# Gated cross-attention and a mixture of 32 experts: seven weight slots with one piece rounded behind each block, and x1 stored as the initial sums

## The diff under test

The sums table 0 is initialised with x1 and its shared part, by GpSimd's queue as soon as the four tiles of a batch are complete; table 1 still gets zeros. x1 is then no longer needed after `mix`, and its buffer belongs to that stage alone; `finish` adds the two tables and nothing else. The weights have seven slots instead of six. The pieces are split at other places: the first piece of the third expert is split ahead of the first block, and then one piece follows behind every block, where before a window's blocks were followed by none, one, two and one. The raw buffers and the amount of loads stay as they are.

```diff
-W_SLOTS = 6
+W_SLOTS = 7
...
 # mix
+        x1 = sb("m_rows", [P, NT, DIM])
...
                             pool.wait_ge(s["y_done"], t + 1)
-                            for rows in sums_scr:
-                                pool.dma_start(rows[bass.ds(t * P, P), :], zeros[:]).then_inc(s["rows_cleared"], 16)
+                            pool.dma_start(sums_scr[1][bass.ds(t * P, P), :], zeros[:]).then_inc(s["rows_cleared"], 16)
...
+                        if before and c == 3:
+                            for j in range(TILES):
+                                at = TILES * (b - 1) + j
+                                pool.wait_ge(s["s_added"], at + 1)
+                                pool.dma_start(sums_scr[0][bass.ds(at * P, P), :], x1[:, bass.ds(at, 1), :].rearrange("p o d -> p (o d)")) \
+                                    .then_inc(s["rows_cleared"], 16)
...
 # experts
-        SPLITS = {1: (0,), 2: (1, 2), 3: (3,)}
...
                         if u >= W_SLOTS:
-                            act.wait_ge(y_done, WINDOW * (u - 2))
+                            act.wait_ge(y_done, WINDOW * (u - 3))
...
                 for i in range(2):
                     high_x(i, i)
+                split_high(2, 0)
                 for s in range(BLOCKS + 2):
                     body(s, s % DEEP, s // DEEP)
-                    if s // WINDOW + 2 < EXPERTS:
-                        for c in SPLITS.get(s % WINDOW, ()):
-                            split_high(s // WINDOW + 2, c)
+                    u, c = (s + 1) // WINDOW + 2, (s + 1) % WINDOW
+                    if u < EXPERTS:
+                        split_high(u, c)
... (split_low on VectorE in the same way)
 # finish
-                    wait(sp, both_done, t - DEEP + 1)
+                    wait(sp, total_done, t - DEEP + 1)
...
-                    dve.tensor_tensor(both[i][:], sums[0][i][:], sums[1][i][:], ALU.add).then_inc(both_done, 1)
-                    dve.wait_ge(both_done, t + 1)
-                    dve.tensor_tensor(total[:, bass.ds(t, 1), :].rearrange("p o d -> p (o d)"), both[i][:],
-                                      x1[:, bass.ds(t, 1), :].rearrange("p o d -> p (o d)"), ALU.add) \
+                    dve.tensor_tensor(total[:, bass.ds(t, 1), :].rearrange("p o d -> p (o d)"), sums[0][i][:], sums[1][i][:], ALU.add) \
                         .then_inc(total_done, 1)
```

More of the change, by code:

```diff
@@ L794, in _, with mix @@
                 iterations(pe, body)
-def mix(nc, sem, a_scr, x, wout, bout, g_xattn, g_ffn, ws1, ws2, wr, br, x1, xn_scr, sums_scr, chosen, ident):
+def mix(nc, sem, a_scr, x, wout, bout, g_xattn, g_ffn, ws1, ws2, wr, br, xn_scr, sums_scr, chosen, ident):
     with ExitStack() as es:
@@ L1586, in _ @@
                     low_x(i, i)
+                split_low(2, 0)
                 for s in range(BLOCKS + 2):
                     body(s, s % DEEP, s // DEEP)
-                    if s // WINDOW + 2 < EXPERTS:
-                        for c in SPLITS.get(s % WINDOW, ()):
-                            split_low(s // WINDOW + 2, c)
+                    u, c = (s + 1) // WINDOW + 2, (s + 1) % WINDOW
+                    if u < EXPERTS:
+                        split_low(u, c)
             @block.tensor
@@ L1643, in _, with finish @@
                 steps(pe, body)
-def finish(nc, sem, sums_scr, x1, out):
+def finish(nc, sem, sums_scr, out):
     DEEP = 4
@@ L1651, in ring @@
             return [es.enter_context(nc.sbuf_tensor(f"o_{name}{i}", [P, DIM], F32)) for i in range(DEEP)]
-        sums, both, total = [ring("even"), ring("odd")], ring("both"), es.enter_context(nc.sbuf_tensor("o_total", [P, NT, DIM], F32))
-        both_done, total_done = sem("o_both_done"), sem("o_total_done")
+        sums, total = [ring("even"), ring("odd")], es.enter_context(nc.sbuf_tensor("o_total", [P, NT, DIM], F32))
+        total_done = sem("o_total_done")
         sums_in, stored = [sem(f"o_sums_in{i}") for i in range(DEEP)], sem("o_stored")
@@ L1740, in program @@
         nc.all_engine_barrier()
-        x1 = es.enter_context(nc.sbuf_tensor("x1", [P, NT, DIM], F32))
         chosen = es.enter_context(nc.sbuf_tensor("chosen", [P, NT, EXPERTS], F32))
@@ L1746, in program @@
         mix(nc, sem, a_scr, x, L0_xattn_Wout, L0_xattn_bout, g_xattn, g_ffn, L0_ffn_Ws1, L0_ffn_Ws2, L0_ffn_Wr,
-            L0_ffn_br, x1, xn_scr, sums_scr, chosen, ident)
+            L0_ffn_br, xn_scr, sums_scr, chosen, ident)
         row_token, row_sum = (es.enter_context(nc.sbuf_tensor(n, [P, BLOCKS], mybir.dt.int32)) for n in ("row_token", "row_sum"))
@@ L1757, in program @@
         experts(nc, sem, wt_scr, w_raw, w_in, xn_rows, xg, x_in, sums_scr, row_token, row_sum, block_plan, block_expert, expert_at, ident)
-        finish(nc, sem, sums_scr, x1, out)
+        finish(nc, sem, sums_scr, out)
 _INS = ["x", "ctx_1024", "fside_BxSx2_0", "g_xattn", "g_ffn", "L0_xattn_Wq", "L0_xattn_Wkv", "L0_xattn_Wout", "L0_xattn_bout",
```

## The computation

```python
x = x + tanh(g_xattn) * (attention(layernorm(x), ctx, rope) @ Wout + bout)      # this is x1, 2048 tokens x 512
xf = layernorm(x)
s = sigmoid(xf @ Wr.T + br)                      # 32 experts in 8 groups
idx = top 6 of the best 4 groups                 # per token
w = s[idx] / sum(s[idx]) * 2.5
moe = sum over e:  gate[:, e] * (square(relu(xf @ W1[e].T)) @ W2[e].T)          # W1[e] 256 x 512, W2[e] 512 x 256
shared = square(relu(xf @ Ws1.T)) @ Ws2.T        # 512 wide
return x + tanh(g_ffn) * (shared + moe)
```

## Where the time went without the edit

| | |
|---|---|
| time of three runs, median | 1588.36 us |
| profiled execution, its own time | 1587.89 us |
| its span | 1586.2 us |
| mean granted TensorE clock | 0.912 |
| TensorE matmuls busy | 1315.7 us (83%) |
| VectorE busy | 970.1 us (61%) |
| ScalarE busy | 715.6 us (45%) |
| GpSimd busy | 537.3 us (34%) |
| idle TensorE at the first matmul of an expert block | 96.8 us |
| moved from and to HBM | 171 GB/s over the span |

### Profiler output for the unedited kernel

How to read it: one execution, slowest core, us unless ns; L and a number is a source line. 1 busy time by engine, 2 the same in 40 slices (tenths; PEclk the granted TensorE clock), 3 DMA queues, 4 the chain that set the end, 5 groups by cost and what they waited for, 6 DMA issues and landing times. The chain is left out here.

```text
span 1586.2 us, 26894 instructions
## 1 busy us (share of the span) xinstructions
PE 1315.7 (83%) x7520; PEld 941.2 (59%) x7521; DVE 970.1 (61%) x1886; ACT 715.6 (45%) x1280; POOL 537.3 (34%) x460
## 2 busy tenths in 40 slices
PE   5997999999999999589995448888878888888770
PEld 4785444444444444367773437777777777777760
DVE  5874677777777775366557954555555555555535
ACT  3332377777777778322220014444444444444420
POOL 2332121222222211221111014556555556655640
PEclk9998599999999999799998778999999899989995
DMA  5778778988999984453310135778778777777768
GB/s 191 204 202 223 190 189 230 212 213 226 218 211 222 217 222 126 148 177 122 113 68 20 54 100 140 168 165 176 173 170 185 177 171 170 170 162 172 149 97 318
DMA packets 177163, 272.09 MB, mean 172 GB/s; under 512 B 38048, under 2 KB 105632, under 8 KB 168896
## 3 DMA queue, kind: packets, MB, share of 16 engines
q1 hardware_dynamic: 142112, 184.70, 42.1%
q0 software_dynamic: 32672, 82.33, 26.0%
q10 hardware_dynamic: 2304, 4.20, 0.7%
HBM read 160.79 MB, written 109.84 MB: 171 GB/s over the span
## 5 line engine op out<-in xcount | busy, mean ns | idle before, releaser
L672 DVE TENSOR_REDUCE a_tops<-a_top_ps 128x1 f32<-128x512 f32 x512 | 329.5, 685 | 130.0 <-PE a_top_ps L733 130.0
L1507 POOL DMA_INDIRECT sums_scr<-e_y,row_sum x128 | 218.7, 1709 | 227.9 <-DVE e_y L1574 218.9
L626 ACT ACTIVATE a_probs<-a_logit_ps 128x1024 f32<-128x1024 f32 x256 | 257.5, 1023 | 72.1 <-PE a_logit_ps L743 70.8
L1605 PE MATMUL e_h_ps<-e_w_hi,e_xT_lo 128*128 x512 | 157.1, 307 | 96.8 <-DVE e_w_lo L1579 85.9
L733 PE MATMUL a_top_ps<-k_op,q_op 48*128 48x512 f32 x512 | 188.1, 524 | 3.1 <-DVE a_tops L672 3.1
L1528 ACT ACTIVATE e_relu<-e_h_ps 128x256 f32<-128x256 f32 x128 | 49.2, 384 | 301.7 <-PE e_h_ps L1607 301.7
L1605 PEld LDWEIGHTS e_h_ps<-e_w_hi,e_xT_lo 128*128 128x128 f32 x512 | 105.5, 206 | 114.3 <-issue 110.0
L1567 DVE TENSOR_TENSOR e_hT_lo<-e_turn_h,e_hT_hi 128x256 fp32r<-128x256 f32 x128 | 54.1, 422 | 187.8 <-ACT e_hT_hi L1535 187.8
L596 POOL TENSOR_TENSOR a_less_hi<-a_minus,a_one 4x512 fp32r<-4x512 f32 x32 | 33.0, 1030 | 360.8 <-ACT a_minus L632 360.8
L1607 PE MATMUL e_h_ps<-e_w_lo,e_xT_hi 128*128 x512 | 153.7, 300 | 0.0
L1606 PE MATMUL e_h_ps<-e_w_hi,e_xT_hi 128*128 x512 | 153.1, 299 | 0.0
(11 more groups left out here) (303 smaller groups left out, 2585.1 us busy)
## 6 DMA issues: line engine op xcount, KB each, us to landing
wt_scr<-a_w_turned SPq DMA_DIRECT2D x32, 1024.0 KB, 4.2
w_raw<-wt_scr SPq DMA_DIRECT2D x32, 1024.0 KB, 8.2
w_raw<-in_L_ffn_W SPq DMA_DIRECT2D x32, 512.0 KB, 4.7
a_w_raw<-in_L_ffn_W SPq DMA_DIRECT2D x32, 512.0 KB, 4.6
q_op<-qT_scr SPq DMA_DIRECT2D x192, 64.0 KB, 4.4
k_op<-kT_scr SPq DMA_DIRECT2D x192, 64.0 KB, 4.6
sums_scr<-m_zeros POOLq DMA_DIRECT2D x34, 256.0 KB, 2.6
p_x<-in_x SPq DMA_DIRECT2D x4, 1024.0 KB, 11.9
```

The lines of the kernel that those rows point to most:

```text
L626: act.activation(probs[s % 2][:, 2 * slot:2 * slot + 2, :].rearrange("p j q -> p (j q)"), logit_ps[slot][:], ACT.Exp, scale=1.0 / math.sqr ...
L672: dve.reduce_max(tops[i][:, head, c:c + 1], top_ps[odd][:], AX.X).then_inc(top_found, 1)
L1507: pool.indirect_dma_start(out=sums_scr[b % 2], out_offset=bass.IndirectOffsetOnAxis(ap=row_sum[:, b:b + 1], axis=0), in_=y[b % DEEP][:], i ...
L1605: pe.matmul(out, lo, w_high_part, start=first, stop=False)
```

## On the chip

Faster: a run takes 3.1% less time than it did.

The kernel takes 1536.65 us, the median of four runs (1530.59 to 1544.7), against 1586.01 us before. The ratio is 0.9694, 95% interval 0.9642 to 0.9745: 49 us faster, where 92 were forecast (from 1588 to 1496), and outside the range that was given. The profiled execution is the fastest of the four (1530.59 us).

A forecast was written before the change was run, and what follows sets the result against it. The expert stage was taken as TensorE-bound within windows, then limited by DMA engines at a share of 0.92. Sum: 1588 + 3 - 88 - 4, about 1499, given as 1496 us, range 1458 to 1532.

The forecast's parts named there:

- the wait for the last piece of weights: Expert stage: TensorE's 3.07 us wait at the next window's first matmul, 85.9 us in all, nearly all of it to go.
- The stretches at a lower clock after some of these waits: Expert stage: matmuls run slower after some waits, the next block taking 4.98 us; this was to go with the waits.
- the gain in the expert stage: Expert stage: some 88 us less than now, 494 us against some 582; up to 138 us if TensorE alone bound it.
- a share of 0.92: Expert stage: DMA engines, busy for 0.77 of 590 us, would reach 0.92 with 454 us of transfers unchanged, giving 494 us.
- scattered sums, gathers or the weight loads: Expert stage: one of these becomes the new wait once the stage takes 494 us; no separate size given.
- stretches without a stall: Expert stage before the change: these were said to show no wait of blocks on gathers or scattered sums.
- The two small terms: Outside the expert stage: about 2.6 us more at the end of mixing, 2 to 6 us less in the last stage.
- The store of the last rows of x1: End of mixing: the last x1 tile's store must land before the stage ends, about 2.6 us more.
- the second addition: Last stage: 0.69 us, and 0.15 us ahead of it, leave each tile's cycle; 2 to 6 us less, less if transfer-bound.
- The strongest way to a slower kernel: Expert stage: denser transfers delay gathers or scattered sums, 0.8 us a block beyond 4.6, about 1690 us; chance of slower 0.02.

## Afterwards

### Why the prediction was wrong

**That the change makes the kernel faster by taking away the wait for the last piece of weights was right, and this is the main cause of the measured 49 us.** Before, TensorE waited 85.9 us in 28 windows for that piece; after, in none. With the pieces put back to their old places and all the rest of the change kept, the kernel took 1591.37 us beside 1588.64 of before, and the waits were back (89.1 us, 29 times). The new places need the seventh slot, which brings nothing by itself. The stretches at a lower clock after some of these waits (a mean of 0.66 from 1228 to 1232 us, between its levels of 1.2 and 2.4 GHz, after TensorE had stood still for 3.07 us) became rarer too: the mean granted clock from 1000 to 1400 us rose from 0.92 to 0.97.

**The prediction put the gain in the expert stage at 88 us, between 138 (TensorE alone, 3.47 us a block) and nothing, from the share of the DMA engines. This step failed.** It took 454 us of transfers, let them be packed to a share of 0.92, and had 494 us; measured were 59.3 us of gain, a stage of 520.3 us, at a share of 0.84 from 1000 to 1400 us. The limit was not how much the engines can move. With four tables of sums instead of two, so that a sum waits for the one four blocks back, the same bytes and the same loads, the stage took 456.0 us and the kernel 1471.9 us, at a share of 0.93 in that stretch (the last stage adds only two of the four tables, so this kernel measures and is of no other use); with the loads cut into four and spread, the share reached 0.98. Nor are the 454 us a fixed amount: over the stage with four tables, 957 to 1413 us, the share was 0.90, which is 410 us for the same transfers. A share of busy time said neither where the limit lay nor how far it was.

**What took the gain back is the wait for a slow landing, in most windows of four blocks.** GpSimd issues for each block a scattered sum and, behind it, the gather for eight blocks later. A sum waits until the sum two blocks earlier has landed, since both go to the same table. A landing takes 5 to 6 us, but up to 10.4 beside a weight load of 1 MB, and there is one such load in every four blocks. GpSimd then stood still, 25 times in 32 windows for 93.0 us in all; pairs of sum and gather cost it 3.2 us, so behind a wait of some 4 us it could hardly catch up on TensorE's 3.47 us a block, and the gathers behind came too late: TensorE waited 43.7 us for them. With four tables TensorE's waits for gathers were 1.4 us. The stage is 64 us shorter there; beside the 43.7 us, the matmuls are faster: 0.148 us of busy time for each from 1000 to 1400 us, at a mean clock of 1.00, against 0.156 at 0.97, which for some 3060 of them is an estimated 25 us. With two tables and only a quarter of each weight load moved, the stage took 451.9 us and the kernel 1469.3 us. The prediction named "scattered sums, gathers or the weight loads" as the new wait, without a price. It read from stretches without a stall that there was no such wait, but after each of them came the wait for the weights, and GpSimd waited for y instead (218.9 us) and only once for a landing. The price could be read before: the longest landing of a scattered sum was 10.3 us already, against 6.9 for two blocks.

The wait as such is there for the result. The Trainium skill (DMA: Bandwidth & Descriptors, Rules for kernel authors) says that an accumulating DMA beside another access of the same bytes can lose a write, and that one has to wait for the earlier DMA's semaphore. No run here shows a lost sum.

**Why the weight load delays the sums.** Bytes in a burst and large packets both count: the same 1 MB issued at once in packets of 2 KB instead of 8 gave 1490.0 us, and two halves in large packets, two blocks apart, gave 1493.3 us, against 1536.65; both together (four pieces of 256 KB in packets of 2 KB, one behind each block) 1476.4 us. The Trainium skill (DMA: Bandwidth & Descriptors, Queues, rings and completion order) says that each DMA engine takes turns between the queues that have work, and drains a whole packet of one before it goes to the next. By that rule smaller packets give the scattered sums their turn sooner; the 47 us of the run with small packets in one burst agree with it, without showing the turns themselves.

**The two small terms were off by their sizes.** The store of the last rows of x1 was to lengthen the mixing stage by 2.6 us, the landing of a store. From the last addition to the next stage it is 7.5 us instead of 0.36. The landing of that store was sized well (2.3 us), but two terms were left out. Two stores of zeros now stand behind it in GpSimd's queue, and the later one lands at 863.6, 4.2 us after the addition; before the change both had landed by 842.4. Only then does GpSimd's drain at the end of the stage begin, 2.84 us, which used to run unseen while TensorE still worked. The last stage was to be 2 to 6 us shorter by the second addition; it is 0.9 us shorter (from the last block's relu to the end 54.1 instead of 55.0), because VectorE now idles 0.6 to 1.7 us a tile for the loads. With the pieces at their old places these terms and all the rest make 2.7 us (0.6 to 7).

**The strongest way to a slower kernel named the right mechanism** (denser transfers delay gathers and sums). Its cost was 0.8 us on each block beyond the mean of before, 4.6; measured was a mean of 4.10 us (520.3 over the 127 steps from the first block to the last), 0.6 us above TensorE's 3.47 and 0.5 below the mean of before.

The sum of the profiled execution: 59.3 us less in the expert stage, 7 more at the end of mixing, 1 more until the first block, 1 less in the last stage, and 5 us less ahead of all that, which the change doesn't touch (the last batch's shared part began at 849.74 and at 844.43, and most of that difference stood already where mixing begins): 57.3 us. The median of four runs has 49.

### What to carry to other kernels

Before a stall is removed, look at what else happens once per period inside it: here a landing of 10 us sat behind the wait for the weights and took back half of what the stage could gain (it gained 59 us, and 124 where no sum had to wait for the slow landing) as soon as that wait was gone. For a chain "issue, wait for the landing two issues back", compare the longest landing under load with two periods, not the median, and not the share of busy DMA engines. A large load that only has to arrive some blocks later can be cut into smaller ones and spread over the blocks, so that it stands less in the way of latency-bound transfers: that alone made this kernel 60 us faster again, at the same bytes. And before a store is moved to the end of a stage, look at what its queue still has to do behind it: here two more stores and a drain of 2.84 us came into the open.

### What was not expected of the hardware

- The busy share of the DMA engines rose to 0.98 over 400 us (215 GB/s) in the kernel with the spread quarter loads, without holding TensorE up (393.6 of 400 us busy). In the changed kernel 0.84 was reached while the kernel waited for landings.
- A scattered sum of a block lands in 4.6 us at the least, 5.2 in the median of before, and 10.3 to 10.4 under a 1 MB load; with loads of 256 KB spread out it was never over 7.2 (1000 to 1400 us in each).
- GpSimd's drain at the end of the mixing stage takes 2.84 us in both kernels. It costs nothing while another engine ends the stage, and its whole length once GpSimd does.
- Two ways of helping the scattered sums that share no mechanism at first sight (packets of 1.8 KB in the same burst; two moments with packets of 6.6 KB) gained nearly the same, 47 and 43 us, and together 60, less than their sum.
